# Index split, expert norm and residual moved from VectorE to GpSimd, ScalarE and TensorE

**Profiler page.** How to read it: one execution, slowest core, us unless ns; L and a number is a source line. 1 busy time by engine, 2 the same in 40 slices (tenths; PEclk the granted TensorE clock), 3 DMA queues, 4 the chain that set the end, 5 groups by cost and what they waited for, 6 DMA issues and landing times.

```text
span 17881.9 us, 328817 instructions
## 1 busy us (share of the span) xinstructions
PE 15267.4 (85%) x67322; PEld 9053.6 (51%) x67322; DVE 17273.4 (97%) x93614; ACT 11792.8 (66%) x21124; POOL 7913.5 (44%) x8105
## 2 busy tenths in 40 slices
PE   4888889888888888889888888888888888888888
PEld 2555555555555555555555555444444444444445
DVE  6999999999999999999999999999999999999996
ACT  2676767676767676767676666666666666666666
POOL 1444444444444444444444444444444444444444
PEclk6999999999999999999999999999999999999999
DMA  1100010101010101010101010000000000000000
GB/s 40 22 17 21 18 22 18 22 18 22 17 22 18 22 17 22 17 22 17 22 17 22 17 22 13 14 12 14 14 13 14 14 14 12 14 12 14 13 13 11
DMA packets 750801, 317.38 MB, mean 18 GB/s; under 512 B 583923, under 2 KB 663635, under 8 KB 748179
## 3 DMA queue, kind: packets, MB, share of 16 engines
q1 hardware_dynamic: 748371, 291.80, 7.8%
HBM read 91.59 MB, written 44.14 MB: 8 GB/s over the span
## 4 chain that ended last, share of the span: by engine, by line
DVE 41%; PE 36%; ACT 8%; SPq 8%; issue 5%; DMA 1%; POOL 0%; ACTq 0%; DVEq 0%; POOLq 0%; another core or an unknown queue 0%
DVE idx L1393 15%; DVE g L1401 14%; DVE w L1390 12%; PE acc L877 10%; PE p_cand L864 7%; SPq L744 6%; PE p_h L913 3%; PE pair L852 3%; PE p_misc L841 3%; PE p_y L925 3%; PE pair L853 3%; ACT w L1192 2%; ACT marks L1098 1%; PE p_h L906 1%; ACT cand L1104 1%
## 5 line engine op out<-in xcount | busy, mean ns | idle before, releaser
L1273 POOL TENSOR_TENSOR cand<-marks,cand 128x512 f32<-128x512 bf16 x4752 | 5529.9, 1164 | 7916.6 <-ACT cand L1104 7910.8
L1393 DVE FIND_INDEX8 idx<-w,g 128x8 uint16<-128x192 f32 x19008 | 6431.5, 349 | 0.0
L1098 ACT ACTIVATE marks<-pair,slot_bias 128x1024 bf16<-128x1024 f32 x4752 | 5281.4, 1111 | 1311.9 <-PE pair L853 1307.0
L1401 DVE MATCH_REPLACE8 g<-w,g 128x192 f32<-128x192 f32 x17424 | 5814.6, 340 | 0.0
L1390 DVE MAX8 w<-g 128x8 f32<-128x192 f32 x19008 | 5764.1, 344 | 0.0
L877 PE MATMUL acc<-cand,gather 128*128 128x512 f32 x9504 | 4919.6, 601 | 311.4 <-ACT gat L1110 303.3
L864 PE MATMUL p_cand<-marks,xbd 128*128 128x512 bf16 x14256 | 4026.2, 393 | 0.0
L852 PE MATMUL pair<-terms,pick 128*128 128x512 bf16 x4752 | 1888.9, 397 | 1212.2 <-ACT marks L1098 1105.7
L1104 ACT ACTIVATE cand<-p_cand 128x512 f32<-128x512 f32 x4752 | 2822.4, 594 | 27.2 <-PE p_cand L864 26.1
L877 PEld LDWEIGHTS acc<-cand,gather 128*128 128x128 f32 x9504 | 1818.3, 193 | 1113.1 <-ACT gat L1110 401.1
L864 PEld LDWEIGHTS p_cand<-marks,xbd 128*128 128x128 bf16 x14256 | 1431.7, 100 | 1812.8 <-issue 252.2
(11 more groups left out here) (147 smaller groups left out, 11279.2 us busy)
## 6 DMA issues: line engine op xcount, KB each, us to landing
terms<-digits SPq DMA_DIRECT2D x594, 128.0 KB, 2.3
terms<-squares SPq DMA_DIRECT2D x594, 128.0 KB, 2.3
xbd<-parts_scratch SPq DMA_DIRECT2D x4752, 3.0 KB
patches_b<-in_patches SPq DMA_DIRECT2D x60, 591.0 KB, 3.9
xin<-x_scratch SPq DMA_DIRECT2D x100, 96.0 KB, 1.9
xsh<-x_scratch SPq DMA_DIRECT2D x99, 96.0 KB, 2.1
h1t<-h_scratch SPq DMA_DIRECT2D x99, 96.0 KB, 1.9
out_rows<-res SPq DMA_DIRECT2D x99, 96.0 KB, 1.7
```

The lines of the kernel that those rows point to most:

```text
L1098: nc.scalar.activation(marks[u % RING][:], pair[:], ACT.Relu, bias=slot_bias[:], scale=-1.0).then_inc(s_hot, 1)
L1273: nc.gpsimd.tensor_tensor(cand[u % DEEP][:], marks[u % RING][:, 1, :], cand[u % DEEP][:], ALU.mult).then_inc(s_kept, 1)
L1393: op = nc.vector.max_index(idx[:, 2 * pair + i, 8 * r:8 * r + 8], tops[i], feats[i])
L1401: nc.vector.match_replace(feats[i], tops[i], feats[i], LOWEST).then_inc(s_sort, 1)
```

**Starting point.**

| | before |
|---|---|
| median of 3 runs | 17882.03 us (17881.87 to 17898.33) |
| profiled execution, its own time | 17883.66 us |
| its span | 17881.9 us |
| busy: PE / DVE / ACT / POOL | 15267.4 (85%) / 17273.4 (97%) / 11792.8 (66%) / 7913.5 us (44%) |
| mean granted TensorE clock | 0.929 |
| chain that ended last, shares | DVE 41%, PE 36%, ACT 8%, SPq 8%, issue 5%, DMA 1% |
| DVE norm of the experts: L1361, L1364, L1372, xcount 99 each | 34.8, 18.0, 47.2 us busy |
| ACT cast of an index part: L1091 and L1092, x297 each | mean 1059 and 1052 ns |
| ACT copy of 128x512, L1104 | mean 594 ns |
| POOL product of 128x512, L1273 | mean 1164 ns |
| DVE instructions in a tile step | about 945 with an image, 943 without |

**Computes.**

```python
h = tok(x)
h = h + attn(layernorm(h))
x2 = layernorm(h)
y = moe_mlp(x2, sg_w, su_w, sd_w)                       # shared
for i in range(16):
    gate_feature = x2 * pe[i] @ gate_w + gate_b
    gate_weight, gate_idx = top_k(gate_feature, 96)
    gate_weight = softmax(gate_weight)
    gathered = take_along_axis(x2, gate_idx, axis=-1)
    y = y + moe_mlp(gathered * gate_weight, eg_w[i], eu_w[i], ed_w[i])
yn = (y - mean(y)) * rsqrt(var(y) + 1e-6) * ln_g + ln_b
h = h + silu(yn @ m1_w + m1_b) @ m2_w + m2_b            # h is the residual h1t below
```

**Patch.**

- The split of an index part leaves VectorE. ScalarE copies the indices as numbers; GpSimd rounds (adding and subtracting a large constant) to get 16 times the high part, and subtracts it for the low part, in three chained operations; ScalarE then makes the high part and the squares. The last part of a tile is now cast in round 2 instead of ahead of round 0.
- The expert norm leaves VectorE but for one reciprocal: ScalarE copies `p_y` with its sum and squares with a sum, GpSimd makes the negative mean and applies the norm.
- The residual is added by a further TensorE product with the identity; ScalarE copies the result instead of VectorE.
- The norm and the two last products move from rounds 25, 27, 29 to 29, 31, 34. SyncE places the last index part behind the load of `xin`. Declarations of semaphores are left out below.

```diff
--- before.py
+++ after.py
@@ -50,6 +50,7 @@
 BLOCKS = E + SHARED
 GATES = E // 2
 LOWEST = -3.0e38
+SNAP = 1.5 * 2.0 ** 27
 BATCH = 4
 EARLY = SHARED + 2 * BATCH
 
@@ -57,14 +58,14 @@
 X_ROUND, EXP_ROUND, SHARED_ROUND = 5, 2, 18
 GATE_ROUNDS = [8, 14, 20, 26, 32, 38, 44, 3]
 BATCH_ROUNDS = [22, 39, 1, 2]
-NORM_ROUND, MLP1_ROUND, MLP2_ROUND = 25, 27, 29
+NORM_ROUND, MLP1_ROUND, MLP2_ROUND = 29, 31, 34
 PER_STEP = 4
 LEAD = PER_STEP
 INSIDE = IMAGES - LEAD
 STAGES = 7
 EMBED, TURNED, QUERY, KEYS0, KEYS1, MEMORY, ATTEND = range(STAGES)
 IMAGE_ROUNDS = [0, 9, 12, 15, 17, 21, 24]
-SQRT_ROUND = 20
+MOMENT_ROUND = 21
 BLOCK_ROUNDS = [23, 25] + [27, 29, 31, 33] + [41, 43, 45, 47] + [3 + 2 * j for j in range(E - 2 * BATCH)]
 DOWN_LAG = 3
 
@@ -108,9 +109,10 @@
     if name == "shared" or (name == "batch" and q < 2):
         return 1 <= k <= TILES
     return k >= 2
-PART_PAIRS = [3, 6]
-SPLIT_STEPS = [ROUNDS * n + 1 for n in PART_PAIRS]
-CAST_ROUNDS = [24, 42]
+PART_PAIRS, FOUND_ROUND = [3, 6], 2
+SPLIT_ROUNDS = [22, 40]
+FLOAT_ROUNDS = [21, 39]
+CAST_ROUNDS, LAST_CAST_ROUND = [24, 42], 2
 SORT_INCS = 2 * 2 * ROUNDS * (E // 2)
 SPLIT = 3
 
@@ -481,10 +483,12 @@
         gat = sb("gat", [128, WIDE])
         act_s = [sb(f"act{b}", [HALF, 2, 2 * 128]) for b in range(2)]
         carrier = sb("carrier", [128, 1])
-        stats = sb("stats_b", [128, 6])
-        mv = sb("mv_b", [128, 2])
+        ysum = sb("ysum", [128, 1])
+        ynmu = sb("ynmu", [128, 1])
+        yssq = sb("yssq", [128, 1])
         sd = sb("sd_b", [128, 1])
         rstd = sb("rstd_b", [128, 1])
+        y = sb("y", [128, D])
         yn = sb("yn", [128, D])
         ynt = sb("ynt", [HALF, 2, 128])
         mid = sb("mid", [HALF, 2, 128])
...
@@ -774,8 +781,6 @@
                         sp.dma_start(terms[c][64:128, half], squares[tokens]).then_inc(s_q, 16)
 
                 def body(k, parity):
-                    if gathers(k):
-                        place_terms(k - 1, PARTS - 1)
                     if sorts(k):
 
                         wait(sp, s_io, 16 * 6 * (k - 1 if with_image(k - 1) or with_image(k) else INSIDE))
@@ -783,6 +788,8 @@
                         sp.wait_ge(s_xtp, k + 1)
                         sp.sem_inc(s_held_sp, 1)
                         sp.dma_start(xin[:], x2_dram[bass.ds(128 * (k + 1), 128)]).then_inc(s_xin, 16)
+                    if gathers(k):
+                        place_terms(k - 1, PARTS - 1)
                     if gathers(k):
                         wait(sp, s_xsp, k - 1)
                         sp.sem_inc(s_held_sp, 1)
@@ -918,7 +925,7 @@
                 def down(k, b):
                     if b == 0:
 
-                        wait(pe, s_yn, k - 1)
+                        wait(pe, s_y, k - 1)
                     pe.wait_ge(s_a, block_count(k, b))
                     for f in range(2):
                         wd = ws_dn[:, b, f, :] if b < SHARED else w_dn[:, b - SHARED, f, :]
@@ -947,8 +954,9 @@
                     claim(k, "mlp2")
                     for f in range(2):
                         nc.tensor.matmul(p_misc[:, 0:D], mid[:, f, :], m2[:, f, :], start=f == 0, stop=False)
-                    nc.tensor.matmul(p_misc[:, 0:D], ones[:, :], m2b[:, :], start=False, stop=True)\
-                        .then_inc(s_op, 1)
+                    nc.tensor.matmul(p_misc[:, 0:D], ones[:, :], m2b[:, :], start=False, stop=False)
+                    pe.wait_ge(s_h1, 16 * (k - 1))
+                    nc.tensor.matmul(p_misc[:, 0:D], ident[:], h1t[:], start=False, stop=True).then_inc(s_op, 1)
 
                 def embed(k):
                     claim(k, "image", EMBED)
@@ -1083,13 +1091,24 @@
                     nc.scalar.activation(g[:, 2 * q:2 * q + 2, :].rearrange("p a b -> p (a b)"),
                                          p_misc[:, 0:2 * D], ACT.Copy).then_inc(s_g, 1)
 
+                def float_index(k, c):
+
+                    if c < PARTS - 1:
+                        act.wait_ge(s_found, len(PART_PAIRS) * k + c + 1)
+                    else:
+                        act.wait_ge(s_nmax, k + 1)
+                    wait(act, s_q, 64 * (PARTS * k + c))
+                    flat = idx[:].rearrange("p a b -> p (a b)")[:, c * WIDE:(c + 1) * WIDE]
+                    nc.scalar.activation(digits[:, 1], flat, ACT.Copy).then_inc(s_flt, 1)
+
                 def cast_index(k, c):
 
                     n = PARTS * k + c
-                    act.wait_ge(s_idx, 2 * (n + 1))
-                    wait(act, s_q, 64 * n)
-                    nc.scalar.activation(squares[:], digits[:].bitcast(U16), ACT.Square).then_inc(s_cast, 1)
-                    nc.scalar.activation(digits[:], digits[:].bitcast(U16), ACT.Copy).then_inc(s_cast, 1)
+                    act.wait_ge(s_idx, n + 1)
+                    floors = squares[:].rearrange("p a b -> p (a b)").bitcast(F32)
+                    nc.scalar.activation(digits[:, 0], floors, ACT.Copy, scale=-1.0 / LO).then_inc(s_cast, 1)
+                    act.wait_ge(s_cast, 2 * n + 1)
+                    nc.scalar.activation(squares[:], digits[:], ACT.Square).then_inc(s_cast, 1)
 
                 def mark(k, u):
 
@@ -1176,11 +1195,13 @@
                 def body(k, parity):
                     p = 1 - parity
                     if gathers(k):
-                        cast_index(k - 1, PARTS - 1)
+                        float_index(k - 1, PARTS - 1)
                     for r in range(UNITS + 1):
                         if gathers(k):
                             if r < UNITS:
                                 mark(k, r)
+                            if r == LAST_CAST_ROUND:
+                                cast_index(k - 1, PARTS - 1)
                             if r:
                                 copy_candidates(k, r - 1)
                             if r in EVICT_ROUNDS:
@@ -1200,6 +1221,8 @@
                             nc.scalar.activation(slot[:, 1, :], p_h[0:HALF, 256:512], ACT.Copy).then_inc(s_si, 1)
                         image_stage(k, r)
                         if sorts(k):
+                            if r in FLOAT_ROUNDS:
+                                float_index(k, FLOAT_ROUNDS.index(r))
                             if r in CAST_ROUNDS:
                                 cast_index(k, CAST_ROUNDS.index(r))
                             if r == X_ROUND:
@@ -1217,9 +1240,17 @@
                         if finishes(k):
                             if r in BATCH_ROUNDS[2:]:
                                 copy_batch(k, BATCH_ROUNDS.index(r))
-                            if r == SQRT_ROUND + 1:
-                                act.wait_ge(s_mv, k - 1)
-                                nc.scalar.activation(sd[:], mv[:, 1:2], ACT.Sqrt, bias=eps[:]).then_inc(s_sd, 1)
+                            if r == MOMENT_ROUND:
+                                act.wait_ge(s_dn, BLOCKS * (k - 1))
+                                nc.scalar.activation(y[:], p_y[:, 0:D], ACT.Copy, accum_out=ysum[:]).then_inc(s_y, 1)
+                            if r == MOMENT_ROUND + 2:
+                                act.wait_ge(s_ym, k - 1)
+                                nc.scalar.activation(yn[:], y[:], ACT.Square, bias=ynmu[:],
+                                                     accum_out=yssq[:]).then_inc(s_yq, 1)
+                            if r == MOMENT_ROUND + 3:
+                                act.wait_ge(s_yq, k - 1)
+                                nc.scalar.activation(sd[:], yssq[:], ACT.Sqrt, bias=eps[:], scale=1.0 / D)\
+                                    .then_inc(s_sd, 1)
                             if r == NORM_ROUND:
                                 act.wait_ge(s_np, k - 1)
                                 for f in range(2):
@@ -1233,6 +1264,10 @@
                                     op = nc.scalar.activation(mid[:, f, :], p_misc[0:HALF, f * 128:(f + 1) * 128],
                                                               ACT.Silu, bias=cols[:, 4 + f:5 + f])
                                 op.then_inc(s_ms, 1)
+                            if r == MLP2_ROUND:
+                                act.wait_ge(s_op, k - 1)
+                                wait(act, s_out, 16 * (k - 2))
+                                nc.scalar.activation(res[:], p_misc[:, 0:D], ACT.Copy).then_inc(s_o, 1)
 
                 copy_xt(-1)
                 for q in range(GATES):
@@ -1246,6 +1281,19 @@
                 def body(k, parity):
                     p = 1 - parity
                     done = UNITS * (k - 1)
+
+                    def split_index(j, c):
+
+                        n = PARTS * j + c
+                        pool.wait_ge(s_flt, n + 1)
+                        pool.sem_inc(s_held, 1)
+                        whole, floors = digits[:, 1], squares[:].rearrange("p a b -> p (a b)").bitcast(F32)
+                        nc.gpsimd.tensor_scalar(floors, whole, 0.5 - LO / 2, SNAP, ALU.add, ALU.add).then_inc(s_floor, 1)
+                        pool.wait_ge(s_floor, 2 * n + 1)
```

(78 more changed lines are left out.)

**Outcome.** Run time stayed within half a per cent, up by 0.17%.

The changed kernel took 17913.83 us (median of 20, 17908.08 to 17918.38) against 17881.95 us before (median of 20, 17865.85 to 17900.29): ratio 1.0017, interval [1.001, 1.0024]. It is slower by 32 us, where 82 us less was forecast.

The account below looks back on a forecast made before the run. VectorE was taken to bound steps without images, the circle through the image store the image steps. 17882 - 187 (39 steps, 4.8 us shorter) + 105 (image steps, +1.8 us each) = 17800 us, range 17690 to 17915.

Parts of the forecast that it names:

- GpSimd's block was put at nothing: GpSimd: the split's three chained operations, about 1.2 us each, fit its idle time (busy for 46%), adding nothing.
- the steps without images were to get 4.8 us shorter: Steps without an image, paced by VectorE: about 4.8 us shorter each, over 39 steps 187 us.
- a way to end slower, at 17931 us: Image circle takes nearly all ScalarE's new work, 4 us a step or 236 us, against 187 gained; slower had chance 0.12.
- VectorE sets the steps without images, and its gain is worth nothing in the image steps.: VectorE is busy 99% without images; in the 59 or so image steps the chain avoids it, so its gain counts nothing.
- The cast in round 2 costs 1.65 us of each image step: ScalarE, image steps: the last index part's cast moves behind the wait for the store, 0.6 + 1.06 = 1.65 us.
- the forecast's terms of 0.6 and 0.3: Image circle: ScalarE's norm and residual work, mostly in idle time, estimated 0.6 us; TensorE's identity product 0.3 us.
- 0.4 for the spread rounds: Image steps: spreading norm and products returns about as much as the 0.4 us from the shorter cast.
- 0.4 for the shorter cast of round 42: ScalarE, image steps: the cast that starts SyncE's queue gets shorter by 0.4 us.
- 3.2 us of work and 1.5 us of idle time: VectorE: split, residual and norm removed, 3.9 us a step, some 3.2 with overlap; split's idle time, 1.5 a step, goes too.
- The idle time of 146 us: VectorE: idle time counted as the split's own, 146 us or 1.5 a step, expected to go with it.

**Why the prediction was wrong.**

The change moved 3.9 us of recorded VectorE work a tile step to ScalarE, GpSimd and TensorE. The forecast was 17800 us; the kernel took 17913.83 us against 17881.95 before, a ratio of 1.0017 [1.001, 1.0024].

**The main cause: in the 60 steps that also process an image, moving the index split lengthens the circle that sets the time.** The circle is the closed chain from the store of one image to the store of the next, since the next image needs the same buffers; its length is the length of the step. VectorE is not on that circle before the change: TensorE, ScalarE, ScalarE's cast of an index part in round 42, SyncE's queue, which that cast starts, and the store of the image are. The change puts two pieces on it: ScalarE's cast of the last index part in round 2, and GpSimd's three split operations in round 22, which come late there behind a norm operation that waits for ScalarE. With only the split moved (1.4 of the 1.82 us by which the image step then grew are the cast in round 2) the kernel took 17933.77 us (ratio 1.0032 [1.0021, 1.0044]); with only norm and residual moved 17854.4 us (ratio 0.9991 [0.9981, 1.0001]). The image step grew from 178.48 us to 181.05 us. With the cast of the last index part taken from round 2 to round 12 it was 179.59 us, with GpSimd's split on a sixteenth of the columns (0.9 us of work in place of 5.0, index parts wrong) 179.60 us, and with both 178.38 us, the length of before; with both the kernel took 17747.55 us (ratio 0.9925 [0.9908, 0.9941]).

Two steps of the forecast failed: GpSimd's block was put at nothing (59 x 1.45 = 86 us), and the steps without images were to get 4.8 us shorter and not 2.80 (39 x 2.0 = 78 us). Either error alone would have left the forecast of 17800 us at 17886 or 17878 us, no change; together they turn a gain into a loss. That the result still lies 1 us below the upper end of the stated range, 17915 us, is luck. The forecast also named a way to end slower, at 17931 us: nearly all of ScalarE's new work on the circle, 4 us a step. It is not what happened; the image step grew by 2.57 us, half of it through GpSimd.

Step by step:

- *VectorE sets the steps without images, and its gain is worth nothing in the image steps.* Right. The steps without images got 2.80 us shorter, the image steps longer; and with both pieces off the circle the image step was 178.38 us against 178.48 before, though VectorE had 3.9 us less recorded work.
- *The cast in round 2 costs 1.65 us of each image step, as it moves from ahead of the wait for the store to behind it.* Right in mechanism and nearly in size: moving it to round 12 gave 1.46 us back, and TensorE's wait for ScalarE in round 2 fell by 1.5 us a step.
- *GpSimd's three operations, 1.2 us each, fit its idle time, as it is busy for 46%.* This is the step that failed most: the term was left at 0 because of the idle share. The two operations with scalars took 1.94 us each, so the block is 5.0 us and not 3.6; and a share of busy time does not say whether a block of 5 us fits. The product of the candidates (`cand`) stands behind it in GpSimd's program, and TensorE's accumulation waits for that product: 90.5 us in 33 steps, two waits of up to 1.7 us in each, where before it had waited 0.5 us at most. With the block down to 0.9 us the step was 1.45 us shorter. Only the block of round 22 counts, about 1.3 us, seen in round 24, which took 8.0 us and then 6.7; the wait for the block of round 40 falls behind the cast that starts SyncE's queue, and is free. And the block is late in round 22 because the norm's first GpSimd operation, ahead of it, waits 1.4 us for ScalarE; with the norm left on VectorE, TensorE did not wait in round 24.
- *ScalarE's work for norm and residual, and the identity product, cost little in an image step* (the forecast's terms of 0.6 and 0.3, less 0.4 for the spread rounds, made 0.5 us). Right: with them alone moved the step was 0.43 us longer. The image step as a whole grew by less than the measured pieces, 1.46, 1.45 and 0.43 us, add up to; something gives 0.8 us back, where the forecast had 0.4 for the shorter cast of round 42, and no run takes that apart.
- *Steps without images get 4.8 us shorter: 3.2 us of work and 1.5 us of idle time.* Wrong, 2.80 us. The idle time of 146 us before the split's first instruction was taken for the split's own, and it is not. With the split gone, the first VectorE instruction behind the end of the sort inherits the wait. Waits of VectorE, 11500 to 17500 us, before and after:

```profile
DVE digits L1340 <- remote: 47.7, 17, 3.4
```

```profile
DVE nmax L1409 <- remote: 45.7, 18, 2.8
```

It comes in 17 of 34 steps before and 18 of 35 after. A pass of the loop holds two steps, so it goes with the passes and not with the split; 1.3 us a step stayed of the 1.4 in this stretch.
- *The work taken away is 3.2 us, from the recorded durations less some overlap.* Too much: VectorE's waits fell from 1.65 to 1.32 us a step in this stretch, and 2.80 less 0.3 us leaves 2.5 us of work. There are two reasons. The first is a mean over the whole trace: it gives the split 254.8 / 99 = 2.6 us a step, but in the steps without images, 11500 to 17500 us, it is 69.8 us in 34 steps, 2.0 us a step:

```profile
L1340 DVE TENSOR_SCALAR digits<-idx 128x512 uint16<-128x512 uint16 x103 | 40.6, 394 | 51.6 <-remote 47.7 <-DVE idx L1393 3.8
L1342 DVE TENSOR_SCALAR digits<-idx 128x512 uint16<-128x512 uint16 x103 | 29.2, 283 | 0.0
```

In the image steps from 4000 to 10000 us it is 3.0 us. The difference is in long records: 117 of the 594 are longer than 0.4 us, up to 1.62, and each of the 117 ends 0.15 us behind the end of a GpSimd instruction, as here:

```profile
8871.12 1.33 POOL L1263 TENSOR_TENSOR w<-gat,w 128x512 f32<-128x512 f32 x1
8871.25 1.35 DVE L1342 TENSOR_SCALAR digits<-idx 128x512 uint16<-128x512 uint16 x1
```

The second reason: a recorded VectorE duration is longer than the time it takes from its neighbours. VectorE before the change, two instructions of the split, 12099 to 12101 us (start, duration):

```profile
12099.82 0.29 DVE L1340 TENSOR_SCALAR digits<-idx 128x512 uint16<-128x512 uint16 x1 [3.00 <-remote]
12100.03 0.29 DVE L1342 TENSOR_SCALAR digits<-idx 128x512 uint16<-128x512 uint16 x1
12100.23 0.17 DVE L1350 TENSOR_SCALAR nmax<-w 128x16 f32<-128x16 f32 x1
```

Recorded 0.29 us, start to start 0.20 us. Over the stretch the six split instructions of a step are 2.04 us recorded and 1.55 us from start to start.

The sum: of the 114 us between forecast and result, 39 x 2.0 = 78 us come from the steps without images and 59 x 0.8 = 47 us from the image steps, together 125; the first and last steps are not in this sum. In the image steps GpSimd's 1.45 us is partly made up for by terms that came out smaller.

**A second reading that fell.** VectorE's sort instructions have longer records after the change (the index search 352 ns against 349), which looked like 1.8 us a step, and GpSimd's load seemed the reason. With most of GpSimd's split work left out the record stayed at 352 ns and the step at 172.25 us. And the pace never changed. VectorE in the changed kernel, at two places where the records differ:

```profile
12004.05 0.60 DVE L1431 MAX8 w<-g 128x8 f32<-128x192 f32 x2
12005.88 0.60 DVE L1431 MAX8 w<-g 128x8 f32<-128x192 f32 x2
```

```profile
12164.81 0.63 DVE L1431 MAX8 w<-g 128x8 f32<-128x192 f32 x2
12166.63 0.62 DVE L1431 MAX8 w<-g 128x8 f32<-128x192 f32 x2
```

A round of the sort takes 1.83 and 1.82 us from start to start, with records of 0.60 and 0.63. Over the whole stretch from 11500 to 17500 us the sort instructions of a step take 170.3 us from start to start, waits left out, before the change as after it. Only the recorded overlap is larger. Why the records wander is open.

The Trainium skill, page "Perfetto Trace Analysis", section "Summary: the profiler window per engine type", says that the recorded window of a VectorE instruction runs from the arithmetic to the acknowledged write; the overlap of 0.09 us between the two split instructions agrees with such a tail, and no run here shows the write itself.

**What to carry to other kernels.**

Ask first, for each stretch, which circle closes the step, and then where each moved piece lands on it: work on an idle engine is free only if the next instruction in that engine's program is not one that the circle waits for, or has slack enough before it. The same block of 5.0 us on GpSimd cost 1.3 us in round 22 and nothing in round 40. In an engine that works in order, a block is compared with the slack behind it, not with the engine's idle share; and the same cast can cost 1.5 us in round 2 and nothing in round 12. When work is taken from the engine that sets the time, count it from start to start in the timeline, in the stretch that is priced and not over the whole trace, and leave idle time out of the sum unless the trace shows that it belongs to the instruction that goes.

**What the hardware showed beyond that.**

- GpSimd on 128x512: a product of two tensors 1.16 us, an operation of one tensor with two scalars 1.94 us, with one bf16 or one f32 input alike. The Trainium skill, page "GPSIMD Engine Reference", section 4.1 "Engine selection", calls operations with one input roughly line-rate and those with two about twice slower than VectorE; here the one with one input is the slower by two thirds, and the measurement decides.
- VectorE loses 2.5 to 3.1 us at every second tile step, ended by something the profile names only as remote, once in each pass of the loop, in all eight kernels. What it waits for was not tried.
- VectorE's 16-bit split instruction on 128x512 is recorded with 0.29 us, and never above 0.31, where no GpSimd instruction runs beside it (392 of 594 records). Beside one, 117 of 202 are above 0.4 us, up to 1.62, and each of these ends 0.15 us behind the end of a GpSimd instruction. It looks as if VectorE waited for GpSimd there; no run tests it, and 85 records beside one are not above 0.4 us.
